# Half of the second weights' expert blocks issued from ScalarE's DMA queue

**Profile.** The page is one execution under the profiler, slowest core; times in us unless marked ns, Lnnn a source line. Parts: engine busy times, 40 slices in busy tenths (PEclk is TensorE's granted clock), DMA queues, the critical chain, the costliest instruction groups (busy, mean ns, idle before and its releaser), DMA issues.

```text
span 1136.0 us, 14316 instructions; the slowest of 8 cores (1120.9 to 1136.0 us)
## 1 busy us (share of the span) xinstructions
PE 911.5 (80%) x4583; PEld 427.4 (38%) x4672; DVE 781.5 (69%) x639; ACT 392.0 (35%) x967; POOL 25.8 (2%) x51
## 2 busy tenths in 40 slices
PE   4899999997787777999999979997573858464675
PEld 2455545443444443444444434442231323122232
DVE  6465359787799998666667665758475757565757
ACT  3577749997577775333332330000000000000000
POOL 1112000000000000000000000000000000000000
PEclk9999999999999998999999999998787878788898
DMA  9999959999899989999999999999999999999997
GB/s 242 206 321 262 247 161 335 340 332 339 271 338 345 317 292 302 333 320 322 330 352 300 317 322 308 312 308 322 311 319 312 330 318 307 331 326 319 312 330 243
DMA packets 78873, 347.94 MB, mean 306 GB/s; under 512 B 8768, under 2 KB 9280, under 8 KB 60368
## 3 DMA queue, kind: packets, MB, share of 16 engines
q1 hardware_dynamic: 67136, 312.41, 83.9%
q0 software_dynamic: 6768, 17.83, 8.2%
q10 hardware_dynamic: 4896, 16.78, 4.2%
HBM read 349.08 MB, written 8.39 MB: 315 GB/s over the span
## 4 chain that ended last, share of the span: by engine, by line
DMA 60%; DVE 22%; PE 11%; issue 5%; ACT 1%; DVEq 1%; SPq 0%; POOL 0%; ACTq 0%; POOLq 0%
DMA ring<-s 35%; DMA wq_s<-s 12%; DMA baseB<-s 10%; PE ps L715 9%; DVE baseA L362 7%; DVE baseA L341 5%; DVE baseB L341 5%; DMA qy<-gw 2%; DVE small L446 1%; PE ps L635 1%; DMA wk_s<-s 1%; DVE gm L341 1%; DMA kh<-x 1%; PE ps L829 0%; DVE wq_s L341 0%
## 5 line engine op out<-in xcount | busy, mean ns | idle before, releaser
L362 DVE SCALAR_TENSOR_TENSOR baseA<-ring,small,baseA 128x1024 f32<-128x1024 f32 (+2 forms) x105 | 131.1, 1249 | 83.9 <-DMA ring<-s 80.3
L362 DVE SCALAR_TENSOR_TENSOR baseA<-baseB,small,baseA 128x1024 f32<-128x1024 f32 (+2 forms) x95 | 118.6, 1248 | 54.5 <-DMA baseB<-s 49.4
L341 DVE SCALAR_TENSOR_TENSOR baseB<-ring,small,baseB 128x2048 f32<-128x2048 f32 x46 | 108.1, 2351 | 36.0 <-DMA ring<-s 34.6
L341 DVE SCALAR_TENSOR_TENSOR baseA<-ring,small,baseA 128x2048 f32<-128x2048 f32 x42 | 98.7, 2350 | 25.6 <-DMA ring<-s 23.5
L666 PE MATMUL ps<-wv_s,xn 128*128 128x512 bf16 (+1 forms) x292 | 72.0, 391 | 3.4 <-ACT wq_s L573 1.4
L780 PE MATMUL ps<-xn,gm 128*128 128x512 bf16 x313 | 71.3, 389 | 1.4 <-ACT qy L587 1.1
L567 ACT ACTIVATE wq_s<-ps,small 112x128 bf16<-112x128 f32 (+1 forms) x152 | 52.9, 373 | 40.2 <-DVE small L446 40.2
L715 PE MATMUL ps<-xn,qy 128*128 128x512 bf16 x248 | 61.3, 395 | 5.5 <-DMA qy<-gw 3.7
L740 PE MATMUL ps<-wk_s,xn 128*128 128x512 bf16 (+1 forms) x264 | 62.0, 384 | 0.4
L740 PE MATMUL ps<-wq_s,xn 128*128 128x512 bf16 x249 | 58.9, 387 | 0.4
L796 PE MATMUL ps<-xn,wq_s 128*128 128x512 bf16 x251 | 55.6, 379 | 3.1 <-ACT xn L601 2.8
(11 more groups left out here) (140 smaller groups left out, 1312.4 us busy)
## 6 DMA issues: line engine op xcount, KB each, us to landing
ring<-s SPq DMA_DIRECT2D x96, 1024.0 KB, 9.1
ring<-s SPq DMA_DIRECT2D x108, 512.0 KB, 7.6
baseB<-s SPq DMA_DIRECT2D x106, 512.0 KB, 7.4
wq_s<-s SPq DMA_DIRECT2D x34, 512.0 KB, 8.2
kh<-x SPq DMA_DIRECT2D x32, 512.0 KB, 11.2
baseA<-s SPq DMA_DIRECT2D x31, 512.0 KB, 7.5
kh<-s SPq DMA_DIRECT2D x11, 1024.0 KB, 12.0
wq_s<-xt ACTq DMA_DIRECT2D x16, 512.0 KB, 9.7
```

Source lines behind the costliest of these rows:

```text
L341: v.scalar_tensor_tensor(dst, block1(n), s(S_G + e), base1[p % 2], op0=ALU.mult, op1=ALU.add).then_inc(S["v_merge"], 1)
L362: v.scalar_tensor_tensor(dst[:, 0:cols], ring2[SLOT2[n]][:, at:at + cols], s(S_G + e), base2[g % 2][:, 0:cols], op0=ALU.mult, op1=ALU.add) ...
```

**Timings so far.**

| | before |
|---|---|
| median of the runs | 1140.05 us (1137.05 to 1143.06) |
| the profiled execution's own time | 1137.59 us |
| its span on the slowest core | 1136.0 us (cores: 1120.9 to 1136.0) |
| PE, DVE, ACT busy | 911.5, 781.5, 392.0 us |
| q1 (SyncE's queue) | 312.41 MB |
| q10 (ScalarE's queue) | 16.78 MB |
| DMA in the chain that ended last | 60% of the span |

**Reference program.**

```python
xn = layernorm(x)                                   # x: 4 x 4096 x 1024, float32
g = (relu(xn @ gate_w1.T + b) @ gate_w2.T + gate_b2).mean(axis=1)     # 8 factors per sequence
mW1 = W1 + sum_e g[e] * TW1[e]                      # 4096 x 1024, per sequence
mW2 = W2 + sum_e g[e] * TW2[e]                      # 1024 x 4096, per sequence
ffn = gelu(xn @ mW1.T + mb1) @ mW2.T + mb2
out = x + attention(xn) + ffn                       # 8 heads, window of 16
```

**Patch.** From group 12 on SyncE issues the base and the blocks of even experts, and ScalarE the blocks of odd experts. Ring places, semaphores and the waits of each block stay. ScalarE's stores and reloads, which stood in a loop of their own, are placed between its groups of blocks: the store of finished rows behind the blocks of the group after the one that finishes them, the reload behind the blocks of the next group.

```diff
+    SHARED = range(12, 32)
+
+    def load_block2(q, g, e):
+        n = 8 * g + e
+        cols = 1024 if g < 31 else 768
...
+        else:
+            q.wait_ge(S["v_merge"], 128 + merged2(before2(n)))
+        q.dma_start(out=ring2[SLOT2[n]][:, 0:cols], in_=s2_d[g, :, 1 + e, 0:cols]).then_inc(S["d_s2%d" % SLOT2[n]], 16)
...
-            for e in range(8):
-                n = 8 * g + e
...
+            for e in range(0, 8, 2 if g in SHARED else 1):
+                load_block2(q, g, e)
...
-        for ht in range(7):
+        def store_group(ht):
             for hf in range(2):
                 a.wait_ge(S["v_out"], 2 * ht + hf + 1)
                 a.dma_start(out=out_d[...], in_=xr[hf]).then_inc(S["d_st%d" % hf], 16)
+        def reload_group(ht):
             for hf in range(2):
-                a.wait_ge(S["d_st%d" % hf], 16 * (ht + 1))
-                load_x(ht + 1, hf)
+                a.wait_ge(S["d_st%d" % hf], 16 * ht)
+                load_x(ht, hf)
+        store_group(0)
+        reload_group(1)
+        for g in SHARED:
+            for e in range(1, 8, 2):
+                load_block2(a, g, e)
+            if g - 1 in OUT_AFTER:
+                store_group(OUT_AFTER.index(g - 1))
+            if g - 2 in OUT_AFTER and OUT_AFTER.index(g - 2) > 0:
+                reload_group(OUT_AFTER.index(g - 2) + 1)
```

More of the change, by code:

```diff
@@ L242, in load_block1 @@
         q.dma_start(out=block1(n), in_=s1_d[p, :, 1 + e]).then_inc(sem, 16)
+    SHARED = range(12, 32)
+    def load_block2(q, g, e):
+        n = 8 * g + e
+        cols = 1024 if g < 31 else 768
+        if n < 2:
+            q.wait_ge(S["v_merge"], 126)
+        elif n < 4:
+            q.wait_ge(S["v_merge"], 128)
+        elif n == FIVE:
+            q.wait_ge(S["t_f1"], 28)
+        else:
+            q.wait_ge(S["v_merge"], 128 + merged2(before2(n)))
+        q.dma_start(out=ring2[SLOT2[n]][:, 0:cols], in_=s2_d[g, :, 1 + e, 0:cols]).then_inc(S["d_s2%d" % SLOT2[n]], 16)
     def sync_prog(q):
```

**After the run.** Change in run time: +1.2%.

The kernel takes 1152.23 us after the change and 1138.13 us before it, timed side by side: the ratio is 1.0119, with a 95% interval of 1.0101 to 1.0136. So it is slower by 13.5 us (1138.13 x 0.0119). Ratios here leave out disturbed executions, so they can differ from the quotient of two medians. The profiled execution spans 1149.0 us on its slowest core, core 5; all eight lie between 1136.8 and 1149.0 us.

A forecast was written before the change was run, and what follows sets the result against it. The prediction took transfers to pace the stage of 325 us, with DMA share 0.99 to 1.00. A gain of 3 us against a loss of about 4 us made +1 us: 1141 us, range 1122 to 1160 us.

The forecast's parts named there:

- the 325 us of the stage: From about 795 us to the last blocks near 1120 us, where the change acts: some 325 us.
- What bounds the stage: Over those 325 us transfers set the pace: DMA share 0.99 to 1.00, about 320 GB/s; 1.64 us per block, merge 1.28.
- SyncE's issue is on no path: Issuing blocks was said to delay nothing in the expert-block stage, so only the transfer engines' pace could change.
- A gain of 3 us from two busy queues: Expert-block stage: 330 GB/s with both queues against 327 with SyncE's almost alone; 0.9% of 325 us, 3 us gained.
- Blocks that land in pairs and reloads in front of odd blocks, 4 us: Expert-block stage: a pair's first block lands later, its place is refilled later, reloads precede odd blocks; about 4 us lost.
- a sum of +1 us: Net over the expert-block stage: 3 us gained against about 4 us lost, so slower by 1 us.
- five ring places keep the queue filled: Expert-block stage: a block lands 8.8 us after issue, about five times 1.64 us, so issues were said to delay nothing.
- The way to the other side: Paired landings let five places run dry: share 0.92, 26 us added, 1166 us; slower by over 2% had chance 0.14.
- the prediction's own formula: Time added in the expert-block stage: 325 us times the fall in DMA share, as in 325 x 0.08 = 26 us.

**Why the prediction was right, and which term was too small.**

**The main cause.** The kernel became 13.5 us slower because its transfer engines now run short of work: the DMA share between 820 and 1100 us falls from 0.99-1.00 to 0.94-0.97 on all cores, worth some 11.6 us over the 325 us of the stage. Consecutive blocks, which must be merged in order, come through two queues that share the engines, and one of the two also holds the stores and reloads of x. A late block holds up the merge of those that landed after it; these keep their ring places (the buffers of 512 KB that a block occupies until it is merged), and few new blocks can be issued. When ScalarE issued the same number of blocks in one run instead of every second one, the ratio to the kernel before was 1.0028 (0.9993 to 1.0064) in place of 1.0119, and the share 1.00. A sixth place brought the split kernel to 1.0036 with a share of 0.99, and left the kernel with one queue at 0.9993.

**What bounds the stage: right.** The prediction said that transfers pace it and that SyncE's issue is on no path. The halved issue load of SyncE bought nothing that can be seen. The Trainium skill says in "DMA: Bandwidth & Descriptors", section "Issuing engines are not separate DMA queues", that transfers issued by different engines interleave on the same 16 engines, and that issuing from several saves only issue time. The traces agree that nothing is gained; that it can lose 1.2% shows in the measurement alone.

**A gain of 3 us from two busy queues: not shown.** The prediction read 0.9% off two stretches of 19 us before the change, 330 GB/s with both queues at work and 327 with SyncE's almost alone. Other stretches of 19 or 20 us on that core lie between 304 and 329 GB/s with stores and reloads and between 308 and 330 without, so the difference is within their scatter. After the change the engines moved 311.5 GB/s at a mean share of 0.954, which is 327 GB/s of busy time beside 323 before (322.6 at 0.999). But with the split kept and a sixth ring place they moved 320.6 at 0.99, which is 324. So a gain of about 1% on the mean of the cores is the most that can be read, and none reached the time.

**Blocks that land in pairs and reloads in front of odd blocks, 4 us: the term that was too small.** The direction was as predicted, and the total of 1152.2 us lies in the range of 1122 to 1160. But the net was 13.5 us and not 1, so this term was 13.5 us, or 16.5 if the gain of 3 us is granted. The 4 us were worked out from no row; that a sum of +1 us had the right sign is luck, and the range did the rest. What made the term small was the reading that five ring places keep the queue filled, taken from a landing 8.8 us after the issue, five times the 1.64 us that a block takes to move. Five blocks at 1.64 us make 8.2 us, so the figure says that the queue was full, and nothing of what it could spare: with a sixth place and one queue the landing took 10.2 to 10.9 us in place of 7.9 to 8.8, and the time stayed the same. In the changed kernel one odd block behind a reload took over 15 us to land, SyncE issued nothing for 10.6 us, and the engines were then busy for 0.60 of 5 us.

**Stores and reloads: a part of it, and only together with the split.** At their later times, with all blocks from SyncE, the ratio was 0.9971. With the split kept and these transfers moved to GpSimd it was 1.0072 (1.0004 for the same move with one queue). That is more than half of the 1.19%. But it goes by the slowest core, and in half of the executions counted one pair of cores took over 10 us longer than the others; where such a pair was profiled, its engines were as busy as those of the other cores and moved less, for a reason that stays open. By the mean span of the eight cores the split alone cost 4.2 us of some 13, and stores and reloads in front of odd blocks the other two thirds. The exact shares stay open. No record here shows single packets, so that the two queues take turns is inferred from the bunched merges alone.

**The way to the other side.** The prediction named a share of 0.92 and 1166 us as the way to be slower by over 2%. That is the mechanism that acted, at a little over half the depth: 0.954, and 325 x 0.046 = 15 us by the prediction's own formula.

**What to carry to other kernels.**

In this kernel, blocks that are consumed in order through a ring of five places were best left in one queue: spread over two, a late block kept the blocks that had landed early in their places, and the engines ran short. If blocks must be split like this, deepen the ring, and keep large unrelated transfers out of the way of every second block; here either step gave back some two thirds of the loss (the second by the mean of the cores). To judge whether a ring has depth to spare, change its depth by one place and look at the time: the landing time of the full queue rose with the place that was added, although the place was worth nothing there.

**What was not expected of the hardware.**

In stretches of 5 us the GB/s do not follow the share of the engines: from 880 to 885 us they are 264 at a share of 0.99, from 885 to 890 us 407 at 1.01. It looks as if bytes are counted when they land, which no run here tests. Over so short a stretch the GB/s alone mislead. Over 280 us the two agree in the kernel before, 320 to 327 GB/s at 0.99 to 1.00 on the eight cores. They part again in the pair of cores that took longer when GpSimd issued the stores and reloads: 297 and 303 GB/s at a share of 0.97, where the other six moved 314 to 323 at 0.97 to 0.98.
